# An 8-core macaron block: weight pieces issued earlier, one slab of c_fc kept on chip, and the seven products in another order

## The edit

Seven things differ. (1) The seven products run as P1, P5, P6, ... where they ran as P1, P6, P5, ...; a slab of ffn A starts after three of its four signs, P5 waits for the S1 operand, P2 for the fourth sign. (2) The four pieces of the second slab of c_fc, the last but one read for the mean, go to a region `wk` (32 KB per partition, where the transposed rows 1024 to 2047 come later) and stay there, so they are not read again; x tiles, their normalized rows and a scratch tile move to other places. (3) With `wp` thereby free, the pieces of the third slab are issued one slab earlier. (4) The first slab is rounded by VectorE where ScalarE did it. (5) VectorE forms the combinations of activations (`dve_turned`) before the mean where it did so after. (6) The LayerNorm work for rows 1024 to 2047 stands ahead of a slab's first additions where it stood behind them. (7) In the first half of the c_proj product two pieces are issued ahead of the loop, and each step then issues the piece of two steps later.

```diff
--- before.py
+++ after.py
@@ -23,24 +23,27 @@
 NBANK = 6
 EV = 10
 EA = 4
-PRODUCTS = ("P1", "P6", "P5", "P2", "P7", "P3", "P4")
+PRODUCTS = ("P1", "P5", "P6", "P2", "P7", "P3", "P4")
 PRODUCTS0 = ("P1", "P3", "P2", "P6", "P5", "P7", "P4")
 A11, A12, A22, S1, S2, S3, S4 = range(7)
 OPERAND = {"P1": A11, "P2": A12, "P3": S4, "P4": A22, "P5": S1, "P6": S2, "P7": S3}
 PIECE = (S3, A22, A11, A12)
 
 
+def loaded_again(k):
+
+    return not (64 <= k < 72 or 192 <= k < 196)
+
+
 def piece_val(k):
 
-    if k < 64:
-        return 16 * (k // 4 + 1)
-    if k < 68:
-        return 16 * 16
-    if k < 192:
-        return 16 * (k // 4)
-    if k < 196:
-        return 16 * 47
-    return 16 * (k // 4 - 1)
+    own = [i for i in range(k % 4, k + 1, 4) if loaded_again(i) and not 56 <= i < 60]
+    return 16 * len(own)
+
+
+def piece_free(k):
+
+    return 0 if 56 <= k < 60 else k - 7 if 60 <= k < 64 or 72 <= k < 76 else k - 3
 
 
 class Ffn:
@@ -171,16 +174,17 @@
     aP = [at(f"aP{h}", [128, 16 * 1024], FP16, o) for h, o in enumerate((O_Y0, O_Y1))]
     acc = at("acc", [128, 4 * 4096], F32, O_ACC)
     xs = [at(f"xs{i}", [128, 2048], F32, o)
-          for i, o in enumerate((O_ACC, O_ACC + 8 * KB, O_Y1, O_Y1 + 8 * KB))]
+          for i, o in enumerate((O_ACC, O_ACC + 8 * KB, O_ACC + 20 * KB, O_ACC + 28 * KB))]
     ys = [at(f"ys{i}", [128, 2048], FP16, o)
-          for i, o in enumerate((O_UL, O_ACC + 16 * KB, O_Y1 + 24 * KB, O_Y1 + 28 * KB))]
-    junk0 = [at(f"junk0{i}", [128, 2048], BF16, O_Y1 + (16 + 4 * i) * KB) for i in range(2)]
+          for i, o in enumerate((O_UL, O_ACC + 16 * KB, O_ACC + 56 * KB, O_ACC + 60 * KB))]
+    junk0 = [at(f"junk0{i}", [128, 2048], BF16, O_Q + (16 + 4 * i) * KB) for i in range(2)]
     junk1 = [at(f"junk1{i}", [128, 2048], BF16, O_ACC + 4 * i * KB) for i in range(2)]
     uu = [at(f"uu{g}", [128, 512], F32, O_ACC + (20 + 2 * g) * KB) for g in range(2)]
     u4 = [at(f"u4{g}", [128, 512], F32, O_ACC + (24 + 2 * g) * KB) for g in range(2)]
     us = [at(f"us{i}", [128, 2048], FP16, O_ACC + (28 + 4 * i) * KB) for i in range(3)]
     tt = [at(f"tt{i}", [128, 8 * 512], FP16, O_ACC + (40 + 8 * i) * KB) for i in range(3)]
     wp = [at(f"wp{i}", [128, 2048], F32, O_W + i * 8 * KB) for i in range(4)]
+    wk = [at(f"wk{i}", [128, 2048], F32, O_Y1 + i * 8 * KB) for i in range(4)]
     qo = [at(f"qo{i}", [128, 7 * 2048], FP8, O_Q + i * 14 * KB) for i in range(2)]
     qs = [at(f"qs{i}", [128, 8192], FP8, O_Q + i * 8 * KB) for i in range(2)]
     ul = [at(f"ul{i}", [128, 1024], FP16, O_UL + i * 2 * KB) for i in range(2)]
@@ -189,6 +193,9 @@
 
     def zz(v):
         return zza if v < 16 else zzb[v % 2]
+
+    def wbuf(k):
+        return wk[k % 4] if 56 <= k < 60 or 68 <= k < 72 else wp[k % 4]
 
     def z_free(v):
 
@@ -233,6 +240,7 @@
     s_cst2 = sem("cst2")
     s_wld = [sem(f"wld{i}") for i in range(4)]
     s_wfree = sem("wfree")
+    s_keep = sem("keep")
     s_r = sem("r")
     s_sign = sem("sign")
     s_cd = sem("cd")
@@ -332,9 +340,13 @@
             bank_no, start = c_bank, True
             if old >= 0:
                 te.wait_ge(F.ev, EV * old + 6 + g + 1)
+            if own and g == 0:
+                te.wait_ge(s_cd, 2 * sl + 1)
             te.wait_ge(F.tc, 4 * h + 1)
         elif p == "P2":
             bank_no, start = a_bank, False
+            if own and g == 0:
+                te.wait_ge(s_sign, 4 * sl + 4)
             te.wait_ge(F.ea, EA * sl + g + 1)
         elif p == "P7":
             bank_no, start = b_bank, True
@@ -370,7 +382,7 @@
         if F.loaded(sl):
             te.wait_ge(*F.qld_wait(sl))
         else:
-            te.wait_ge(s_sign, 4 * (s + 1))
+            te.wait_ge(s_sign, 4 * s + 3)
         if s == 0:
             for i in range(4):
                 te.wait_ge(F.yT[i], 32 * (h + 1))
@@ -577,14 +589,21 @@
 
 
 
+    def piece_wait(e, k):
+
+        if 56 <= k < 60 or 68 <= k < 72:
+            e.wait_ge(s_keep, 64)
+        else:
+            e.wait_ge(s_wld[k % 4], piece_val(k))
+
     def act_mean(se, k, wi, p):
-        se.wait_ge(s_wld[k % 4], piece_val(k))
+        piece_wait(se, k)
         if wi == 1 and p == 0:
             se.wait_ge(s_part, 1)
             se.wait_ge(s_ynorm, 16)
         if k >= 2:
             se.wait_ge(s_wfree, k - 1)
-        se.activation(out=(junk1 if wi else junk0)[k % 2][:], in_=wp[k % 4][:], func=AF.Abs,
+        se.activation(out=(junk1 if wi else junk0)[k % 2][:], in_=wbuf(k)[:], func=AF.Abs,
                       bias=0.0, scale=1.0,
                       accum_out=pmat[:, p:p + 1]).then_inc(s_wfree, 1)
 
@@ -601,7 +620,7 @@
             to = qo[slot][:, PIECE[u % 4] * 2048:(PIECE[u % 4] + 1) * 2048]
         else:
             to = qs[slot][:, (u % 4) * 2048:(u % 4 + 1) * 2048]
-        i = se.activation(out=to, in_=wp[k % 4][:],
+        i = se.activation(out=to, in_=wbuf(k)[:],
                           func=AF.Sign, bias=col(V_NMAGIC), scale=1.0, saturate=False)
         i.then_inc(s_sign, 1)
         se.wait_ge(s_sign, u + 1)
@@ -609,12 +628,12 @@
 
     def act_round(se, k, u):
 
-        se.wait_ge(s_wld[k % 4], piece_val(k))
-        if u == 0:
+        piece_wait(se, k)
+        if u == 4:
             se.wait_ge(s_scale, 1)
-        if k in (64, 65, 66, 67):
-            se.wait_ge(s_wfree, k - 3)
-        se.activation(out=wp[k % 4][:], in_=wp[k % 4][:], func=AF.Identity, bias=col(V_MAGIC),
+        if k < 72:
+            se.wait_ge(s_wfree, k - 11)
+        se.activation(out=wbuf(k)[:], in_=wbuf(k)[:], func=AF.Identity, bias=col(V_MAGIC),
                       scale=col(V_INV)).then_inc(s_r, 1)
 
     def act_p1(se, F, sl, g):
@@ -676,8 +695,6 @@
                     se.wait_ge(s_lnv, j + 1)
                     se.activation(out=col(V_STD, 2), in_=col(V_VAR, 2), func=AF.Sqrt,
                                   bias=0.0, scale=1.0).then_inc(s_lns, 1)
-            for u in range(4):
-                act_round(se, 64 + u, u)
             for u in range(4):
                 act_sign(se, 64 + u, u)
         for s in range(16):
@@ -896,7 +913,7 @@
         ve.drain()
 
     def dve_round_w(ve, k, u):
-        ve.wait_ge(s_wld[k % 4], piece_val(k))
+        piece_wait(ve, k)
         if k in (64, 65, 66, 67, 192, 193, 194, 195):
             ve.wait_ge(s_wfree, k - 3)
         ve.tensor_scalar(out=wp[k % 4][:], in0=wp[k % 4][:], scalar1=col(V_INV + u // 64),
@@ -1118,18 +1135,20 @@
             for j in range(4):
                 dve_ln0_stats(ve, j)
                 dve_ln0_norm(ve, j)
+            for i in range(1, 5):
+                dve_turned(ve, F, 0, i)
             dve_mean(ve, 0)
             dve_scale(ve, 0)
-            for i in range(1, 5):
-                dve_turned(ve, F, 0, i)
+            for u in range(4):
+                dve_round_w(ve, 64 + u, u)
             dve_s1(ve, 0)
             dve_s2(ve, 0)
         for s in range(16):
-            dve_slab_a(ve, F, s)
             if first and s in (1, 4, 7, 10):
                 dve_ln0_stats(ve, 4 + s // 3)
             if first and s in (2, 5, 8, 11):
                 dve_ln0_norm(ve, 4 + s // 3)
+            dve_slab_a(ve, F, s)
             if first and s < 15:
                 dve_s1(ve, s + 1)
             if s == 15:
@@ -1457,13 +1476,14 @@
 
         src = cfc_h if k < 128 else cpj_h
         k %= 128
-        sl = 15 - k // 4 if k < 64 else (k - 64) // 4
+        sl = (15 - k // 4 if k < 64 else (k - 64) // 4)
         return src[sl, :, (k % 4) * 2048:(k % 4 + 1) * 2048]
 
     def sp_piece(sy, k):
-        if k >= 4:
-            sy.wait_ge(s_wfree, k - 3)
-        sy.dma_start(out=wp[k % 4][:], in_=piece_src(k)).then_inc(s_wld[k % 4], 16)
+        if piece_free(k) > 0:
+            sy.wait_ge(s_wfree, piece_free(k))
+        done = s_keep if 56 <= k < 60 else s_wld[k % 4]
+        sy.dma_start(out=wbuf(k)[:], in_=piece_src(k)).then_inc(done, 16)
 
     def sp_x0(sy, t):
         if t >= 4:
@@ -1478,9 +1498,7 @@
     def sp_turn0(sy, t):
         sy.wait_ge(s_ynorm, t + 1)
         if t == 8:
-            sy.wait_ge(s_wfree, 64)
-            for i in range(4):
-                sy.wait_ge(A.yT[i], 32)
+            sy.wait_ge(s_wfree, 72)
         sp_turn(sy, A, ys[x_slot(t)], t)
 
     def sp_q(sy, F, sl):
@@ -1516,7 +1534,8 @@
                 if k >= 14 and (k - 14) % 5 == 0 and (k - 14) // 5 < 8:
                     sp_turn0(sy, (k - 14) // 5)
             for t in range(4, 64):
-                sp_piece(sy, 64 + t)
+                if t >= 8:
+                    sp_piece(sy, 64 + t)
                 s = t // 4
                 if t % 4 == 2 and s in (4, 7, 10, 13):
                     sp_turn0(sy, 8 + 2 * (s // 3 - 1))
@@ -1541,6 +1560,9 @@
                     sp_piece(sy, k)
                     k += 1
         v = 18
+        if first:
+            sp_piece(sy, 196)
+            sp_piece(sy, 197)
         for h in range(2):
             for i in range(16):
                 sl = 32 + h * 16 + i
@@ -1554,8 +1576,9 @@
```

(5 more changed lines are left out.)

## What the kernel has to compute

```python
def ternary_quantize(w):
    scale = max(mean(abs(w)), 1e-5)
    return scale * clip(round(w / scale), -1, 1)

def ffn(x, c_fc, c_proj):                 # x [2048, 2048], c_fc and c_proj [2048, 8192]
    h = x @ ternary_quantize(c_fc)
    h = square(relu(h))
    hmax = max(h.max(-1), 1e-5)           # per row
    h = round(h / hmax * 255) / 255 * hmax
    return h @ ternary_quantize(c_proj).T

x = x + 0.5 * ffn(layernorm(x), c_fc, c_proj)
x = x + attention(layernorm(x), Wq, Wk, Wv, Wo)   # softmax over channel pairs
x = x + 0.5 * ffn(layernorm(x), c_fc, c_proj)
```

## Where the time went without the edit

| what | value |
| --- | --- |
| time, median of 3 runs | 5237.82 us (5227.81 to 5373.05) |
| time of the profiled execution | 5235.74 us |
| span of its slowest core | 5233.9 us |
| spans of all cores | 5201.9 to 5233.9 us |
| busy: PE, DVE, ACT, POOL | 4612.1, 2108.1, 1322.0, 301.5 us |
| PE share of the span | 88% |

### One profiled run, no edit

How to read it: one execution, slowest core, us unless ns; L and a number is a source line. 1 busy time by engine, 2 the same in 40 slices (tenths; PEclk the granted TensorE clock), 3 DMA queues, 4 the chain that set the end, 5 groups by cost and what they waited for, 6 DMA issues and landing times.

```text
span 5233.9 us, 58683 instructions; the slowest of 8 cores (5201.9 to 5233.9 us)
## 1 busy us (share of the span) xinstructions
PE 4612.1 (88%) x21292; PEld 2085.0 (40%) x21292; DVE 2108.1 (40%) x2906; ACT 1322.0 (25%) x1265; POOL 301.5 (6%) x336
## 2 busy tenths in 40 slices
PE   0089899976666599999999999998999999999999
PEld 0034344432222244444444444443444444444444
DVE  1178754443343444432212100244334454444442
ACT  4566645522222221121121111111001111111110
POOL 0033310000000010000000000000000000001000
PEclk9999999988888799999999999999999999999999
DMA  9988989953344362150211212493323333225222
GB/s 306 304 284 278 286 287 323 322 180 131 138 145 145 140 217 78 63 185 1 96 65 57 105 65 61 133 217 127 129 111 129 130 145 134 79 79 200 78 79 89
DMA packets 245511, 800.79 MB, mean 153 GB/s; under 512 B 115056, under 2 KB 115184, under 8 KB 182768
## 3 DMA queue, kind: packets, MB, share of 16 engines
q1 hardware_dynamic: 193584, 507.10, 30.6%
q0 software_dynamic: 51648, 289.95, 15.0%
HBM read 599.85 MB, written 171.97 MB: 147 GB/s over the span
## 4 chain that ended last, share of the span: by engine, by line
PE 75%; DMA 12%; DVE 5%; issue 3%; SPq 2%; ACT 1%; DVEq 0%; ACTq 0%; POOLq 0%
PE ps L420 26%; PE ps L362 25%; DMA wp<-cpj 8%; PE ps L510 4%; PE ps L562 4%; PE ps L546 4%; PE ps L495 4%; PE ps L531 4%; DMA wp<-cfc 4%; PE ps L472 2%; SPq L1476 2%; DVE acc L1098 2%; DVE zzb L1073 1%; DVE aP L1084 1%; DVE mbh L983 1%
## 5 line engine op out<-in xcount | busy, mean ns | idle before, releaser
L420 PE MATMUL ps<-qs,aP 128*128 128x512 fp8e4 x8192 | 1802.0, 383 | 258.1 <-ACT qs L604 252.8
L420 PEld LDWEIGHTS ps<-qs,aP 128*128 128x128 f16 x8192 | 808.0, 99 | 1251.5 <-issue 306.9
L362 PE MATMUL ps<-yTA,qo 128*128 128x512 f16 x4096 | 915.6, 382 | 55.6 <-ACT qo L604 39.4
L362 PE MATMUL ps<-tt,qo 128*128 128x512 f16 x3072 | 685.6, 380 | 29.5 <-DVE qo L999 20.4
L1098 DVE SCALAR_TENSOR_TENSOR acc<-ps,vec,acc 128x512 f32<-128x512 f32 x512 | 383.6, 749 | 727.1 <-PE ps L420 706.5
L362 PEld LDWEIGHTS ps<-yTA,qo 128*128 128x128 fp8e4 x4096 | 402.8, 98 | 547.7 <-issue 73.0
L638 ACT ACTIVATE zzb<-zzb 128x1024 f32<-128x1024 f32 x224 | 236.7, 1057 | 1020.1 <-DVE zzb L1073 1020.0
L362 PEld LDWEIGHTS ps<-tt,qo 128*128 128x128 fp8e4 x3072 | 299.7, 98 | 397.4 <-issue 40.0
L587 ACT ACTIVATE junk<-wp 128x2048 bf16<-128x2048 f32 x128 | 244.0, 1908 | 197.3 <-DMA wp<-cfc 116.3
L1073 DVE SCALAR_TENSOR_TENSOR zzb<-ul,mb 128x1024 f32<-128x1024 f16 x224 | 272.1, 1215 | 3.9 <-DMA ul<-u_d 2.6
L983 DVE TENSOR_TENSOR mbh<-us,mbh 128x1024 f16<-128x1024 f16 x252 | 255.0, 1012 | 13.7 <-DVE mbh L980 0.5
(11 more groups left out here) (115 smaller groups left out, 2714.8 us busy)
## 6 DMA issues: line engine op xcount, KB each, us to landing
wp<-cfc SPq DMA_DIRECT2D x124, 1024.0 KB, 10.3
wp<-cpj SPq DMA_DIRECT2D x124, 1024.0 KB, 9.0
qo<-q1d POOLq DMA_DIRECT2D x46, 1792.0 KB, 8.7
u_d<-us POOLq DMA_DIRECT2D x128, 512.0 KB, 3.1
ul<-u_d SPq DMA_DIRECT2D x256, 256.0 KB, 3.1
wst<-watt SPq DMA_DIRECT2D x64, 1024.0 KB, 4.8
qs<-q2d SPq DMA_DIRECT2D x48, 1024.0 KB, 4.9
q1d<-qo POOLq DMA_DIRECT2D x16, 1792.0 KB, 11.3
```

The costliest lines, as they stand in the source:

```text
L362: i = te.matmul(bank(bank_no), qo[slot][:, o:o + 128], moving(h, p, k), start=(start and k == 0), stop=(k == 7), skip_group_check=not start)
L420: i = te.matmul(bank(b), aP[kp % 2][:, jl * 1024 + tc * 128:jl * 1024 + (tc + 1) * 128], qs[slot][:, jl * 512:(jl + 1) * 512], start=(jl = ...
```

## Expected

TensorE was taken to set the time almost everywhere, with the change acting where it waits. From 5238 us, 260 for the c_proj stage and 30 for the c_fc product were subtracted, giving 4948 us, range 4920 to 5005.

## Timing with the edit

Faster: a run takes 5.6% less time than it did.

The kernel after takes 4942.19 us (median of 4 runs; lowest 4938.36), where the kernel before took 5237.82 us. The ratio of the two is 0.9442, with a 95% interval of 0.9415 to 0.947: 5237.82 x (1 - 0.9442) = 292 us less. A trace is read on its slowest core, which is core 7 before and core 4 after; where a number is the mean of the eight cores of a trace, the text says so.

The account below looks back on a forecast made before the run.

Parts of the forecast that it names:

- the main step: First half of c_proj product: pieces issued two steps ahead hide the landing, TensorE sets the pace, 260 us removed.
- the stage of 715 us: First half of the c_proj product, 16 slabs read as 1115 to 1830 us, TensorE busy for 462 us.
- the saving of 260: First half of the c_proj product: 715 us falling to 455 us, so 260 us removed.
- The allowance for ragged starts: First half of the c_proj product: 2048 x 0.215 = 440 us of matmuls, taken as 455 us.
- The one step read off the timeline: c_proj loop before the change: pieces issued at 1303.25 and 1315.44, so 12.2 us per piece, 49 us per slab.
- the strongest way to a slower kernel: c_proj pieces land later or delay u loads, steps stay 12 us, LayerNorm delays c_fc: about 5260 us; slower, chance 0.01.
- the new order's saving: c_fc product: S2 operand asked for one product later, so the twelve waits on S2, 20.4 us, should go.
- 10 us of its waits for signs: c_fc product: of 39.4 us waiting for signs, 18.5 ahead of the first slab, 10 us is taken back.
- the 30 us: c_fc product and its start: 30 us in the sum, for S2 waits of 20.4 us and 10 us of sign waits.

## Review

### Why the time came out as forecast, and which steps of the prediction failed

The forecast was 4948 us (4920 to 5005), 290 us less than before, and the kernel took 4942.19 us, 292 us less by the ratio. The forecast of the main step, that the landing of a piece would leave the loop and TensorE would set its pace, held. Two sizes were wrong: the length of the c_proj stage (the first half of ffn A's c_proj product), which was read too short, and what the new order of the products saves, which came out at about half. The sum is as near as it is partly by luck, as told below.

**The cause.** The main cause of the gain is that in the first half of ffn A's c_proj product the landing of a weight piece no longer stands in the loop. Each step issued a load of hidden activations and then the piece which that same step needed, in one in-order queue of SyncE. The load waits until VectorE has done the step's multiplication, so the piece went out only then, and VectorE stood idle until it had landed: 412.6 us of waiting in 60 waits, steps of 11.4 us in the mean where TensorE's work is 6.9 us. With the piece of two steps later issued in that place VectorE waits 3.7 us for pieces, and the stage takes 458.9 us for 728.7. With this part of the change alone the stage took 459.9 us and the kernel 4991.05 us; with everything but this part the waits of TensorE for signs were still 241.1 us and the kernel took 5208 to 5215 us. (On the chip of these two runs the kernel before took 5241.80 and 5251.05 us.)

The Trainium skill (DMA: Bandwidth & Descriptors, section Anatomy of one DMA — SWDGE (gpsimd) path) has the general form of it: a semaphore wait of a transfer happens on the sequencer that issues it, before dispatch. The trace agrees for SyncE's queue: from 1200 to 1800 us it stood for 539.9 us in 52 waits for VectorE's multiplication, at the load, and the piece went out 0.42 us behind the load in the steps shown (1302.83 and 1303.25, 1315.02 and 1315.44).

**The first step that failed: the stage of 715 us, and so the saving of 260.** The saving measured 269.8 us on the slowest cores. The stretch was ended at 1830 us, while the sixteenth slab ran on; the stage began at 1115.07 us and ended at 1849.13 - 5.31 = 1843.8 us, and its true length is 728.7 us:

```profile
1814.08 29.74 PE L420 MATMUL ps<-qs,aP 128*128 128x512 fp8e4 x128 [21.13 <-ACT qs L604]
1849.13 51.09 PE L420 MATMUL ps<-qs,aP 128*128 128x512 fp8e4 x229 [5.31 <-DMA qs<-q2d]
```

The allowance for ragged starts was sound: 440 us of pure matmul work was raised to 455, and 458.9 was measured. A stretch has to be cut at the first and last instruction of the stage. The one step read off the timeline, 12.2 us and so 49 us per slab, was also longer than the mean, 11.4 and 45.5 us, but the sum did not use it. The slowest core has the longest stage before: as means of eight cores the stage went from 717.3 to 452.9 us, 264.4 us less.

**The two components.** TensorE's waits fell from 252.8 to 11.6 us, which is 241.2 of the 269.8. The other 28.6 are work that ran faster (728.7 - 252.8 = 475.9 against 458.9 - 11.6 = 447.3), the granted clock going from 0.82 to 0.99. The clock was not a cause of its own; it followed the waits. The first stretches of a slab of the kernel before, ahead of which TensorE had waited 17.1 us, show it (us, length, then busy time and instructions of PE, PEld, DVE, ACT and POOL, PEclk, DMA share, GB/s):

```profile
1314.32:1318.00 3.68, 3.68 (x9) 1.39 (x10) 0.57 (x1) 1.06 (x1) 0.53 (x1) 0.50 0.66 266
1318.00:1321.00 3.00, 3.00 (x11) 1.19 (x10) 0.00 (x0) 0.00 (x0) 0.00 (x0) 0.71 0.87 169
1321.00:1344.70 23.70, 23.70 (x111) 10.58 (x108) 8.68 (x10) 6.12 (x4) 0.00 (x0) 1.00 0.39 139
```

The clock is 0.50 of 2.4 GHz, its lower level of 1.2 GHz, when the slab starts, nine matmuls take 3.68 us, and it is back at full before the slab is a quarter done. The fifteen slabs that had waited took 29.06 to 30.67 us, where one that had not took 27.79: about 2 us each. The Trainium skill (TensorE: Matmul & The Clock Gate, Part 1: The HAM clock gate) describes an array clock that is halved after idleness and released by activity; these rows agree.

**The traffic.** 233 GB/s at a DMA share near 0.66 was forecast for the shortened stage, and 229 GB/s at 0.69 was measured. The median landing of a piece in the stage rose from 5.8 to 6.4 us only, and that of a load of hidden activations, which goes out in the same queue, stayed (3.2 and 3.1 us). So the strongest way to a slower kernel, that transfers land so much later when they are denser that a step stays at 12 us, did not come about. The traffic was no limit before: it was 148 GB/s at a DMA share of 0.42.

**The second step that failed: the new order's saving, taken as the whole of the S2 waits.** The forecast for all that lies ahead of the stage was 30 us: 20.4 us, the twelve waits of TensorE for the operand S2, which the new order asks for one product later, and 10 us of its waits for signs. The S2 waits did go, but about half of them came back under other names. With the old order put back in the kernel after, and compared on one chip with a kernel that has the new one, TensorE waited 20.5 us for S2, and its waits for signs were shorter by 6.5 us and those for VectorE's first addition by 4.6 (means of eight cores); its c_fc product took 831.9 us against 822.7. So the order is worth 9 us. That rests on one trace against two, and the product varies by about as much between runs: the kernel after took 814.6 us for it when it was first measured. A wait taken off an engine counts only as far as the next wait leaves it. The waits for the addition are four, in the slabs in which VectorE does LayerNorm statistics ahead of it.

**What made the 30 us come out.** All parts but the earlier issue of the c_proj pieces, taken together, gave 35 us (20 to 50). By the traces the c_fc product was 22.5 us shorter with them (845.3 and 822.8 us, means of eight cores on one chip; 21.2 us between the kernels before and after), and the wait ahead of the first slab fell by 8.7 us (18.5 to 9.8), as VectorE now rounds the first slab and has formed the combinations of activations before. So 22.5 - 9.2 = 13.3 us of the product and these 8.7 us come from the parts other than the order, 22 us where the forecast had 10. Two errors nearly cancel here, and that is luck. Which part gives the 13.3 us was not tried: keeping the second slab on chip, issuing the third sooner and moving the LayerNorm work stand undivided in it. On the profiled cores of the kernels before and after the gain at the start was nearly cancelled, as the mean of c_fc ended 7.3 us later (255.5 and 262.8 us); as means of eight cores it ended 2.8 us later (252.9 and 255.7), and it differs between the cores of one run by more (250.3 to 262.8 us in the kernel after), so it isn't laid to the change.

### What to carry to other kernels

Where a queue issues in order, look at what stands ahead of a transfer: a piece that goes out behind a load tied to the present step is only fetched when it is already wanted, however many buffers are free. Four buffers for pieces were there all the time; one step of lead took steps of 11.4 us to 7.2, and the second step cut VectorE's waiting from 52.8 to 3.7 us but gave the stage only 3 us more. Multiply a loop's gain out over a stage cut at its true first and last instruction, and add what TensorE's clock gives back when its waits go. Don't book a wait that a new order removes as saved before you have looked at which wait comes next: here 20.5 us of waits were worth 9.

### What the runs showed of the hardware that was not expected

**A wait too short to matter for the sum still costs the clock.** With one step of lead in place of two, a slab that had waited 6.02 us took 29.94 us and one that had waited 3.84 us took 29.47 us, against 27.79 us for slabs that had waited 1.22 us or less. The c_fc product of the kernel after shows the same: the first sixteen matmuls of a slab took 6.36, 5.30 and 5.20 us after waits of 3.91, 4.50 and 7.78 us, and 3.62 us after no wait. So a short wait cost about 2 us on top of itself, as much as waits of 13 to 29 us in the kernel before, whose slabs took 29.1 to 30.7 us. Behind the wait of 6.02 us, in the columns named above, the granted clock (PEclk, third from the end) was 0.64, then 1.00:

```profile
1138.93:1145.00 6.07, 6.07 (x19) 2.33 (x20) 2.70 (x6) 1.27 (x2) 0.56 (x1) 0.64 0.93 265
1145.00:1168.00 23.00, 23.00 (x108) 10.43 (x107) 13.11 (x15) 9.07 (x6) 0.00 (x0) 1.00 0.88 309
```

**One store took 45.6 us to land, and it is what is left of TensorE's waits for signs in the stage.** In the kernel after, ScalarE's first sign of the third slab waits for the store of the first slab, which has the same buffer and was issued at 1098.7 us; that is TensorE's one wait of 11.6 us. In order, ScalarE's wait, the landing times of these stores from 1090 to 1200 us, and of the three loads of 2 MB that GpSimd had issued between 1095.3 and 1097.8 us:

```profile
ACT qs L623: 20.5, 1
...
DMA to landing us min/median/max: 5.0/18.1/45.6
```

```profile
DMA to landing us min/median/max: 16.6/30.0/41.9
```

The store stands right behind 6 MB of loads, and the DMA engines were 0.8 or more busy from 1110 us up to its landing at 1144.3 us. Later stores, of the same size, landed in 4.8 us (median of the stage). The Trainium skill (DMA: Bandwidth & Descriptors, section Issuing engines are not separate DMA queues) says that transfers of all issuing engines end up on the same 16 DMA engines and interleave there; the pieces issued beside it by SyncE landed in 17.1 us against 6.4 over the stage, which agrees. In the kernel before, the second slab waited 29.15 us where the later ones waited 13 to 21, with the same three loads under way. The eight cores of the kernel after tie the wait to the store: it landed 35.2, 42.9, 38.0, 45.3, 45.6, 36.9, 35.6 and 44.7 us after its issue, TensorE waited 1.7, 9.3, 4.0, 11.3, 11.6, 2.9, 1.5 and 10.7 us, and the difference is 33.5 to 34.1 us on all of them. That the loads are what delays the store was not tried: no run here moved them away.
